# The scatters of a step ahead of its deviation on GpSimd, from the 24th step on

## The edit

From step 24 on, GpSimd issues a step's scatters first and computes the deviation, the third part of q and the biases after them. Before step 24 the order stays. The waits of each operation are the same.

```diff
+    LAST_FIRST = 24
...
+            def scatters(j):
+                for back in (3, 2, 1):
+                    q = counted(j + (-back))
+                    if q is not None and back in shares[UNITS[q][1]]:
+                        scatter_unit(q, shares[UNITS[q][1]][back])
+
             def step(j):
                 g, u, before_g = projecting(j)
+                if j.base >= LAST_FIRST:
+                    scatters(j)
                 deviation(j + (-3))
                 if u == 0 and before_g is not None:
                     third_q(before_g)
                 if u == 1 and g is not None:
                     add_bias(g)
-                for back in (3, 2, 1):
-                    q = counted(j + (-back))
-                    if q is not None and back in shares[UNITS[q][1]]:
-                        scatter_unit(q, shares[UNITS[q][1]][back])
+                if j.base < LAST_FIRST:
+                    scatters(j)
                 if u == 3 and g is not None:
                     third_k(g)
```

## What the kernel has to compute

```python
x = x + xattn(layernorm(x), ctx, ctx, Wq, bq, Wk, bk, Wv, bv, Wo, bo)
xf = layernorm(x).reshape(N, C)                 # N = 4096, C = 128
top_logits, top_idx = top_k(xf @ w_g.T, 2)
rank = ...                                      # place of the token in its expert's queue
buf = zeros((E, capacity, C)).at[top_idx, rank].add(xf)
h = square(relu(einsum('ecd,edf->ecf', buf, c_fc)))
expert_out = einsum('ecf,efd->ecd', h, c_proj)
x = x + sum(expert_out[top_idx, rank] * probs, axis=1)
```

## Where the time went without the edit

| | us |
|---|---|
| time, median of 3 runs | 420.85 (420.75 to 421.28) |
| profiled execution, its time | 421.75 |
| profiled execution, its span | 420.0 |
| busy: TensorE | 340.3 |
| busy: VectorE | 263.4 |
| busy: ScalarE | 241.7 |
| busy: GpSimd | 237.0 |
| first operation of the deviation in step 24 | 179.40 |
| first operation of the deviation in step 34, the last | 235.89 |
| last scatter begins | 246.84 |

### Profiler output for the unedited kernel

The page is one execution under the profiler, slowest core; times in us unless marked ns, Lnnn a source line. Parts: engine busy times, 40 slices in busy tenths (PEclk is TensorE's granted clock), DMA queues, the critical chain, the costliest instruction groups (busy, mean ns, idle before and its releaser), DMA issues.

```text
span 420.0 us, 12635 instructions
## 1 busy us (share of the span) xinstructions
PE 340.3 (81%) x4290; PEld 291.2 (69%) x4290; DVE 263.4 (63%) x817; ACT 241.7 (58%) x580; POOL 237.0 (56%) x398
## 2 busy tenths in 40 slices
PE   5609997998989898989798309999999999999400
PEld 4306675776767676767576208999999999999400
DVE  6707787698888779788533414555555555555467
ACT  4622886888687877666443104555555555555254
POOL 3770333436878874777755740666666666666500
PEclk9955999899999989899755556999999999999955
DMA  5999999999878496954122014333423334231098
GB/s 163 313 273 333 310 347 275 330 293 304 193 172 237 118 234 152 228 112 120 43 75 77 33 54 128 103 95 114 124 76 102 91 104 128 71 101 44 18 335 265
DMA packets 80773, 70.22 MB, mean 167 GB/s; under 512 B 7005, under 2 KB 68583, under 8 KB 80720
## 3 DMA queue, kind: packets, MB, share of 16 engines
q1 hardware_dynamic: 76112, 61.13, 52.7%
q0 software_dynamic: 4608, 8.40, 6.3%
HBM read 31.43 MB, written 39.26 MB: 168 GB/s over the span
## 4 chain that ended last, share of the span: by engine, by line
PE 37%; issue 24%; POOL 22%; DMA 7%; SPq 4%; DVE 3%; ACT 2%; POOLq 1%; DVEq 0%; ACTq 0%
PE bank L1446 17%; POOL slots_d L632 12%; PE bank L1410 5%; PE bank L1411 5%; PE bank L1412 5%; PE bank L1420 2%; POOL vare L613 2%; POOL minus L615 2%; DMA va<-result_d 2%; DMA k_stack_d<-kp 1%; POOL shift L621 1%; DMA q_stack_d<-qp 1%; SPq L373 1%; SPq L395 1%; DVE xr L1178 1%
## 5 line engine op out<-in xcount | busy, mean ns | idle before, releaser
L674 POOL DMA_INDIRECT result_d<-rows x80 | 78.5, 981 | 55.7 <-issue 55.4
L948 DVE TENSOR_REDUCE mr<-bank 128x4 f32<-128x512 f32 x128 | 83.9, 678 | 25.8 <-PE bank L1293 24.8
L762 ACT ACTIVATE pr<-bank 128x512 f32<-128x512 f32 x128 | 74.1, 601 | 25.3 <-PE bank L1298 24.7
L632 POOL DMA_INDIRECT slots_d<-rows,slot x64 | 65.1, 1017 | 22.3 <-issue 22.0
L1446 PE MATMUL bank<-w,va 128*128 128x128 f32 x640 | 77.6, 275 | 0.0
L1289 PE MATMUL bank<-qs,ks 48*128 48x128 bf16 x512 | 65.6, 231 | 13.5 <-ACT pr L762 6.1
L1446 PEld LDWEIGHTS bank<-w,va 128*128 128x128 f32 x640 | 74.8, 192 | 0.0
L1144 DVE SCALAR_TENSOR_TENSOR va<-bank,va 128x512 f32<-128x512 f32 x80 | 54.6, 691 | 22.6 <-ACT va L849 21.8
L1289 PEld LDWEIGHTS bank<-qs,ks 48*128 48x128 bf16 x512 | 44.6, 100 | 29.9 <-issue 18.1
L1298 PE MATMUL bank<-nT,pick 48*128 48x128 bf16 x512 | 65.3, 231 | 0.0
L1293 PE MATMUL bank<-ks,qs 48*128 48x128 bf16 x512 | 53.5, 233 | 10.2 <-DMA ks<-k_stack_d 10.2
(11 more groups left out here) (137 smaller groups left out, 662.1 us busy)
## 6 DMA issues: line engine op xcount, KB each, us to landing
slots_d<-empty SPq DMA_DIRECT2D x40, 264.0 KB, 5.1
qs<-q_stack_d SPq DMA_DIRECT2D x32, 192.0 KB, 5.4
ks<-k_stack_d SPq DMA_DIRECT2D x32, 192.0 KB, 5.6
rows<-slots_d SPq DMA_DIRECT2D x40, 132.0 KB, 2.8
result_d<-zeros SPq DMA_DIRECT2D x8, 512.0 KB
k_stack_d<-kp SPq DMA_DIRECT2D x8, 384.0 KB
q_stack_d<-qp SPq DMA_DIRECT2D x8, 384.0 KB
w<-in_L_ffn_c_fc SPq DMA_DIRECT2D x9, 256.0 KB
```

What stands on the lines that cost most here:

```text
L632: pool.indirect_dma_start(slots_d, bass.IndirectOffsetOnAxis(ap=slot[:, b, k:k + 1], axis=0), rows[:, b, :], None, bounds_check=E * 2 * N ...
L674: pool.indirect_dma_start(result_d, bass.IndirectOffsetOnAxis(ap=br[v % (2 * NCH)][:, t, D:D + 1].bitcast(I32), axis=0), ys[v % NCH][:, t, ...
L762: act.activation(pr[c][:], bank[2 + c % 2][:], ACT.Exp, scale=SCALE).then_inc(s["ex"], 1)
L948: dve.tensor_reduce(mr[b.base % 2][:, at:at + HC], bank[c % 2][:].rearrange("p (h k) -> p h k", h=HC), AX.X, ALU.max).then_inc(s["mx"], 1)
```

## Expected

The prediction took GpSimd, never at rest from about 174 to 206 us, then TensorE at the lower clock through step 31, as the bounds. Late steps +3.5 and the drain -1.5 gave about +2 us: 423 us, range 416.5 to 428.5.

## Measured

Slower: a run takes 1.6% more time than it did.

The changed kernel takes 424.14 us (median of 20 runs, 420.96 to 428.64). The kernel before takes 419.44 us over 20 runs beside it (413.44 to 422.22). The ratio is 1.0164, with a 95% interval of 1.0129 to 1.0199, by the runs within 1.5% of the fastest of their kernel (11 of 20 before, 19 of 20 after); by the medians of all runs it is 1.011. So the change makes the kernel slower, by some 5 to 7 us. Single runs of either kernel spread over 8 to 9 us, so small differences are told by the intervals, not by one run.

A forecast was written before the change was run, and what follows sets the result against it.

The forecast's parts named there:

- GpSimd's backlog moves the deviations by their scatters: Steps 24 to 28: each deviation comes later by its step's scatters, 2.6 to 5.1 us; GpSimd's total stays.
- steps 29 to 31 ... run some 3 to 4 us later: Steps 29 to 31 stay bound by TensorE and run 3 to 4 us later; entered the sum as +3.5 us.
- the counter-case: Steps 28 to 31: clock stays high, GpSimd's 2.7 us idles go, less 1 us for slots; 416.5 us, faster 0.38.
- the drain: From step 32: scatters fill GpSimd's 2.75 us idle, deviation about 1.3 us later, last scatter about 1.5 us earlier.
- the clock: TensorE's clock falls no later than before and stays low; falling in step 24 would cost up to 429 us.

## Afterwards

### Why the prediction was right in its direction and short in its size

The prediction was a slower kernel, by about 2 us, from +3.5 us for late steps up to step 31 and -1.5 us for a faster drain behind them. The kernel became slower by 4.7 us between the medians (419.44 to 424.14 us), which is 1.1%, and by 1.64% by the ratio. In the profiles the last scatter begins 4.08 us later, counted from the deviation of step 23: 3.98 us up to the slots of step 31 and 0.10 us behind them.

**Main cause.** With its scatters ahead of it, a deviation waits for their length and for the newest slots. It then comes too late for ScalarE, whose last exponential stands behind it, and TensorE waits 9.3 us for exponentials instead of 3.1 us. TensorE's late step delivers the next slots late, and GpSimd, whose work fills this stretch, idles for them 5.03 us in step 29 and 4.83 us in step 32, where it idled 2.73 and 2.75 us for moments before. Together that begins the last scatter 4.08 us later. A second profile of the changed kernel gives the same within 0.02 us.

Lateness without any wait for slots was measured by putting the two scatters of step 28 alone first: 0.47% more time (0.02 to 0.92%), the last scatter 2.5 us later. With only the scatters with slots known for two steps or more put first, the kernel took 0.56% more than before (0.07 to 1.04%); with only those with fresh slots put first, 1.19% more (0.58 to 1.80%). How the cost divides between late deviations and the waits for slots is not shown beyond that.

**Right: GpSimd's backlog moves the deviations by their scatters.** Forecast were 2.6 us in step 24 and about 5 us in step 27, of which step 28 gives 2.7 us back; measured 2.54, 5.10 and then 2.55 us back. The engine takes its instructions in the order of the program: in both profiles a deviation in the backlog begins within 0.1 us of the end of the scatter that stands before it. The Trainium skill, "TensorE: Matmul & The Clock Gate", section "Architectural detail: the array is 16× 32×32, not 1× 128×128", says of GpSimd's instruction queue that it is strictly first in, first out for each of the engine's Q7 cores; the trace agrees, since the two scatters of step 29, waiting for their slots, hold everything behind them for 5.03 us.

**Near in size, by another path: "steps 29 to 31 ... run some 3 to 4 us later".** This term was 3.5 us, and the slots of step 31 (the places for the scatters, which VectorE counts at a step's end) come 3.98 us later. But the path was not the forecast one, in which TensorE bounds these steps and passes on a delay of one size. The slots of step 28 come 7.8 us later, those of step 29 3.7 us, those of step 30 1.3 us and those of step 31 4.0 us. TensorE loses time to late exponentials and to a step at the lower clock, gains time in the stretch at the higher clock (214 to 223 us), and loses it again. That the sum of these comes out near 3.5 us is partly luck. The loop through the slots was priced at about 1 us, and only in the counter-case; GpSimd's waits for them measured 5.03 and 4.83 us. The loop should have been read off the order of waits: once the scatters stand first, a deviation depends on the count of the step before, and that count depends, through an exponential, on the deviation before it.

**Wrong: the drain.** The forecast filled GpSimd's idle time of 2.75 us in step 32 with two scatters, let the deviation behind them start about 1.3 us later, and took 1.5 us off the last scatter, since eight scatters back to back become six. In the changed kernel nothing was filled: GpSimd idled 4.83 us ahead of these scatters. Counted from the slots of step 31, the deviation of step 32 starts 3.43 us behind them instead of 1.58 us, 1.85 us later, since the first scatter begins 0.8 us behind the end of the slots' writing (230.66 to 231.47 us) and the two take 2.45 us. From the deviation to the last scatter it takes 17.87 us instead of 19.62 us, only 1.75 us less, where the forecast needed 2.8 us. The six scatters are not back to back: two of them begin 1.66 and 1.69 us behind the one before instead of 1.28 us. Together the drain changes by 0.10 us the wrong way, from 21.20 to 21.30 us, and this missing 1.5 us is most of what the forecast lacks of the 4.08 us. With the new order from step 32 on alone the kernel took 0.28% less than before, with an interval from 0.70% less to 0.15% more, so the time shows no gain either.

**Half right: the clock.** The forecast let it fall no later than before and stay low. It fell earlier, at about 186 us, recovered, fell again at about 203 us, was high again from 214 to 223 us and fell a third time. The Trainium skill, "TensorE: Matmul & The Clock Gate", section "HAM oscillation — how this bites in real kernels", describes a clock that falls again and again where TensorE waits, there for a DMA, between short stretches of work. The trace agrees in kind: the three falls lie in or just behind stretches in which TensorE waited 3.65, 1.86 and 2.45 us for an exponential. The other case, a clock that stays high and a gain of about 4 us, didn't come: the clock was low while TensorE worked toward the slots of steps 28 and 31, and GpSimd idled for both.

### What to carry to other kernels

Order on an in-order engine is a choice of which wait stands ahead of which. Before placing work A ahead of work B, write down what A waits for and follow it back: if it comes from an earlier B through other engines, the new order closes a loop, and its length is that of the whole round, not of A. Where A only fills an idle time ahead of B, B still comes later by what A overruns, so add up the whole stretch to its last instruction before you count a gain: here a forecast gain of 1.5 us came out as nothing. Even work that is ready costs when it is put ahead of what other engines wait for: two ready scatters in one step cost 0.47%.

### What the runs showed of the hardware that was not expected

The stretches of low clock don't lie in the same place in every profile, even where the instructions are the same. In the kernel before, the granted clock was 1.00 from about 173 to 203.8 us and 0.50 from there to 249 us. With only the steps from 32 changed, so with the same code up to there, it was 0.50 from about 182 to 192 us and from 199 to 202 us, and 1.00 from 203 to 222 us, and the deviation of step 30 followed that of step 29 after 4.66 us, where it took 6.99 us before. One step of this loop thus differs by over 2 us from profile to profile. The spread of one and the same kernel goes with the clock: of 23 runs of the kernel before on one chip, the three fastest (414.89 to 416.51 us) had a mean granted clock of 0.893 to 0.895, and the slowest (424.25 us) 0.858. That the clock is its cause was not tested.

The clock is not the whole cost of the change, though. On one chip four runs of the changed kernel with mean clocks of 0.863 to 0.874 took 426.7 us on average, and the 14 runs of the kernel before within these same clocks 421.7 us. What the changed kernel also lacks are the runs at the highest clocks: of 24 runs of the kernel before on that chip 6 had 0.888 or more, and of 24 runs of the changed kernel none had more than 0.881.

All this also means that a single profile of an experiment can look better than its times: with the known scatters first, the profile's span was 417.7 us, below the 420.0 us of the kernel before, while its median of 12 runs, 421.52 us, was above the 419.95 us of the kernel before.
